# Attention with routed experts on one core: who copies the short transposes out of PSUM

**Profile.** The page is one execution under the profiler, slowest core; times in us unless marked ns, Lnnn a source line. Parts: engine busy times, 40 slices in busy tenths (PEclk is TensorE's granted clock), DMA queues, the critical chain, the costliest instruction groups (busy, mean ns, idle before and its releaser), DMA issues.

```text
span 1282.8 us, 36752 instructions
## 1 busy us (share of the span) xinstructions
PE 1231.7 (96%) x14536; PEld 917.3 (72%) x14536; DVE 975.8 (76%) x2077; ACT 897.5 (70%) x1961; POOL 661.8 (52%) x814
## 2 busy tenths in 40 slices
PE   4899999999999999999999999999999999879898
PEld 2677777777777777777777777777777777568786
DVE  5877777777777777777777777777777778778985
ACT  2677777777777777777777777777777777634343
POOL 1665555555555555555555555555555554223232
PEclk8899999999999999999999999999999999979999
DMA  7211212221112222222222212212211122000000
GB/s 194 50 47 47 51 46 48 51 50 38 39 45 51 52 51 51 52 51 51 51 51 51 51 46 49 51 43 51 51 43 38 41 50 67 2 1 17 9 17 25
DMA packets 34341, 59.89 MB, mean 47 GB/s; under 512 B 7104, under 2 KB 17408, under 8 KB 34176
## 3 DMA queue, kind: packets, MB, share of 16 engines
q1 hardware_dynamic: 29952, 55.50, 17.9%
q10 hardware_dynamic: 4224, 2.10, 0.5%
HBM read 5.15 MB, written 2.10 MB: 6 GB/s over the span
## 4 chain that ended last, share of the span: by engine, by line
PE 88%; DVE 6%; ACT 2%; issue 2%; POOL 1%; DMA 1%; SPq 0%; DVEq 0%; POOLq 0%; ACTq 0%
PE s_ps L896 30%; PE o_ps L935 19%; PE turned L910 14%; PE m_ps L864 10%; PE m_ps L855 10%; PE turned L1080 2%; PE turned L1070 1%; DVE neg_max L643 1%; DVE xT L683 1%; PE turned L1082 1%; POOL probs L392 1%; PE s_ps L1040 1%; PE s_ps L1041 1%; PE s_ps L1042 1%; DVE stats L602 1%
## 5 line engine op out<-in xcount | busy, mean ns | idle before, releaser
L643 DVE TENSOR_REDUCE neg_max<-s_ps 128x1 f32<-128x1024 f32 x512 | 621.4, 1214 | 250.4 <-PE s_ps L896 250.2
L363 POOL TENSOR_SCALAR probs<-probs,rden 128x128 f32<-128x128 f32 (+7 forms) x512 | 375.1, 745 | 466.5 <-DVE rden L660 466.5
L453 ACT COPY probsT<-turned 128x128 f32<-128x128 f32 (+7 forms) x512 | 325.1, 635 | 206.9 <-PE turned L910 205.9
L444 ACT ACTIVATE probs<-s_ps,neg_max 128x1024 f32<-128x1024 f32 (+7 forms) x512 | 380.5, 743 | 57.8 <-DVE s_ps L649 31.5
L935 PE MATMUL o_ps<-probsT,v 128*64 128x128 f32 (+1 forms) x3456 | 293.9, 308 | 0.0
L910 PEld LDWEIGHTS turned<-ident,probs 64*128 64x128 f32 x4608 | 204.4, 138 | 109.1 <-issue 70.2
L935 PEld LDWEIGHTS o_ps<-probsT,v 128*64 128x64 f32 x3456 | 212.1, 137 | 92.9 <-issue 69.3
L910 PE MATMUL turned<-ident,probs 64*128 64x64 f32 x4608 | 239.2, 227 | 4.6 <-POOL probs L363 2.8
L896 PE MATMUL s_ps<-k_high,q_high 64*128 64x512 f32 x512 | 232.8, 455 | 8.9 <-DMA k_low_swap<-k_low 7.2
L896 PE MATMUL s_ps<-k_high_swap,q_high_swap 64*128 64x512 f32 x512 | 233.0, 455 | 0.8 <-ACT probs L444 0.6
L896 PE MATMUL s_ps<-k_low_swap,q_high_swap 64*128 64x512 f32 x512 | 201.6, 394 | 0.0
(11 more groups left out here) (130 smaller groups left out, 1524.7 us busy)
## 6 DMA issues: line engine op xcount, KB each, us to landing
q_high_swap<-q_high SPq DMA_DIRECT2D x64, 256.0 KB, 3.5
q_low_swap<-q_low SPq DMA_DIRECT2D x64, 256.0 KB, 4.4
k_high_swap<-k_high SPq DMA_DIRECT2D x64, 128.0 KB, 2.2
k_low_swap<-k_low SPq DMA_DIRECT2D x64, 128.0 KB, 2.3
stream<-in_L_attn_x SPq DMA_DIRECT2D x4, 512.0 KB, 6.2
out<-wqk ACTq DMA_DIRECT2D x8, 256.0 KB, 2.3
wo<-in_L_attn_Wo SPq DMA_DIRECT2D x1, 512.0 KB, 6.9
wqk<-in_L_attn_Wq SPq DMA_DIRECT2D x1, 448.0 KB, 6.5
```

Of the source, the lines that this page charges most:

```text
L363: nc.gpsimd.tensor_scalar(pr[:, 0:(t + 1) * P], pr[:, 0:(t + 1) * P], rden[:, s % STEPS:s % STEPS + 1], 1.0, ALU.mult, ALU.mult).then_inc( ...
L444: nc.scalar.activation(probs[s % P_SLOTS][:, 0:(t + 1) * P], s_ps[k][:, 0:(t + 1) * P], ACT.Exp, bias=neg_max[:, s % STEPS:s % STEPS + 1], ...
L453: nc.scalar.copy(probsT[group % 3][:, row:row + t + 1, block % 2, :].rearrange("p j (r q) -> p r j q", r=2), turned[:, :, 0:(t + 1) * DH]. ...
L643: nc.vector.tensor_reduce(neg_max[:, s % STEPS:s % STEPS + 1], s_ps[k][:], AX.X, ALU.max, negate=True)\
```

**Old kernel.**

| | before |
|---|---|
| median of runs | 1289.28 us |
| profiled execution | 1285.01 us, span 1282.8 us |
| TensorE busy | 1231.7 us, 96% |
| VectorE busy | 975.8 us, 76% |
| ScalarE busy | 897.5 us, 70% |
| GpSimd busy | 661.8 us, 52% |
| chain that ended last | TensorE 88%, VectorE 6%, ScalarE 2% |
| ScalarE's copies `probsT<-turned` | 512, 325.1 us |

**Reference program.**

```python
h = layernorm(x)
s = einsum('bhid,bhjd->bhij', q * scale, k)          # q, k, v = h @ Wq, h @ Wkv
gm = max(s, axis=-1)
p = where(causal_mask, 0.0, exp(s - gm))
x = x + (p @ v / (sum(p) + EPS)).merge_heads() @ Wo + bo
x = x + moe(layernorm(x))                             # 8 experts, top 4, and a shared one
```

**Change tried.** The short tile's copy moves from ScalarE to VectorE, behind the short tile's mask of the next block and ahead of the addition to the residual. It is a `tensor_scalar` multiplication by 1.0 with the same source and destination. ScalarE keeps the long tile's copy at its place. (`FIRST_T` = 1 is the short tile, `SECOND_T` = 0 the long one; `t_taken[1]` is now signalled by VectorE.)

```diff
-            def take_T(block, k):
-                group, t = block // 2, tile_of(block, k)
-                row = GROUPS[group % 4][0] + 1 if k == 0 else 0
+            def take_long(block):
+                group, (short, long) = block // 2, GROUPS[block // 2 % 4]
                 at_least(sc, pv_done, group - 2)
-                sc.wait_ge(t_ready[k], block + 1)
+                sc.wait_ge(t_ready[0], block + 1)
                 nc.scalar.copy(
...
                     if block >= 2:
-                        take_T(block - 2, SECOND_T)
+                        take_long(block - 2)
                     exps(block, 0)
                     exps(block, 1)
-                    if block >= 1:
-                        take_T(block - 1, FIRST_T)
                     take_unit(n, e)
...
+            def take_short(block):
+                group, short = block // 2, GROUPS[block // 2 % 4][0]
+                at_least(dve, pv_done, group - 2)
+                dve.wait_ge(t_ready[1], block + 1)
+                nc.vector.tensor_scalar(
+                    probsT[group % 3][:, 0:short + 1, block % 2, :].rearrange("p j (r q) -> p r j q", r=2),
+                    turned[:, :, 0:(short + 1) * DH].rearrange("p r (j q) -> p r j q", q=DH), 1.0, None,
+                    ALU.mult).then_inc(t_taken[1], 1)
...
                     row_max(block, 1)
                     mask(block, 1)
+                    if block >= 1:
+                        take_short(block - 1)
                     if UNITS[e][0] == "project" and n > 0:
                         add(n - 1, UNITS[e][1])
...
             denominators(PAIRS * BLOCKS - 1)
             invert(PAIRS * BLOCKS - 1)
+            take_short(PAIRS * BLOCKS - 1)
             spread(0, TILES - TB)
```

More of the change, by code:

```diff
@@ L446, in exps @@
                                      accum_out=exp_sum[:, s % STEPS:s % STEPS + 1]).then_inc(exp_done, 1)
-            def take_T(block, k):
-                group, t = block // 2, tile_of(block, k)
-                row = GROUPS[group % 4][0] + 1 if k == 0 else 0
+            def take_long(block):
+                group, (short, long) = block // 2, GROUPS[block // 2 % 4]
                 at_least(sc, pv_done, group - 2)
-                sc.wait_ge(t_ready[k], block + 1)
+                sc.wait_ge(t_ready[0], block + 1)
                 nc.scalar.copy(
-                    probsT[group % 3][:, row:row + t + 1, block % 2, :].rearrange("p j (r q) -> p r j q", r=2),
-                    turned[:, :, 0:(t + 1) * DH].rearrange("p r (j q) -> p r j q", q=DH)).then_inc(t_taken[k], 1)
+                    probsT[group % 3][:, short + 1:short + long + 2, block % 2, :]
+                    .rearrange("p j (r q) -> p r j q", r=2),
+                    turned[:, :, 0:(long + 1) * DH].rearrange("p r (j q) -> p r j q", q=DH)).then_inc(t_taken[0], 1)
             def take_wide(m, what, c):
@@ L496, in _ @@
             end = PAIRS * BLOCKS
-            take_T(end - 2, SECOND_T)
-            take_T(end - 1, FIRST_T)
-            take_T(end - 1, SECOND_T)
+            take_long(end - 2)
+            take_long(end - 1)
             take_heads(PAIRS - 1, 1)
```

**Outcome.** The kernel now needs 0.72% more time.

The changed kernel takes 1296.17 us, the median of 7 runs (1293.62 to 1298.42); the kernel before, run beside it, 1285.70 us (1284.41 to 1289.32). The ratio is 1.0072, 95% interval 1.0051 to 1.0093. Its profiled execution has a span of 1291.6 us, 8.8 us longer than before, at the same mean granted clock of TensorE (0.983 and 0.984 of full speed). The runs of either kernel lie in two groups some 4 us apart (1284.4 to 1285.7 and 1289.2 to 1289.3 us before, 1293.6 to 1294.1 and 1298.0 to 1298.4 after, one at 1296.2), so that the medians differ by 10.5 us where each group has moved by about 9.

What follows compares the result with a forecast made beforehand. TensorE, busy for 96% of the span, was taken to set the pace. A delay of 0.2 to 0.25 us in each of 31 pairs adds 6 to 8 us, giving 1295 us, range 1284 to 1303.

Steps and rivals of the forecast that it cites:

- Nothing is gained by a freer ScalarE: ScalarE in the head-pair steps: without short copies it only waits longer before long ones; exponentials start no earlier, gain none.
- Most blocks have room for the copy: VectorE at block borders: mostly about 1 us of waiting; a 0.30 us copy usually ends before the next scores.
- the addition stands behind the copy, and the delay reaches TensorE: Third block of a pair: copy 0.30 and addition 0.68 us make the next row maximum 0.2 to 0.3 us late.
- The rival, that the modelled ends of matmuls hide slack: Behind the third block's addition: TensorE never sees the delay, about 1288 us; chance of within 0.5% was 0.45.
- The failed term: VectorE in a pair's third block: copy 0.30 plus addition 0.68 us after the transposes, freeing it at 653.41 or 653.5.
- The block behind this addition had no slack: After the third block's addition: exponential ended 657.17, next scores began 657.29; loss 0.2 to 0.25 us per pair.
- The addition in the last block of a pair costs little: Last block of a pair: the addition is delayed likewise, but about 0.2 us of slack follows it.
- The missed term: First and last pair: no separate loss was forecast; the sum had only 0.2 to 0.25 us in each of 31 pairs.
- the oversized one: Delay behind the third block's addition: 0.2 to 0.25 us in each of 31 pairs, 6 to 8 us.
- Contention: The forecast names no contention and gives it no size; its sum has only the delay behind the addition.

**Why the prediction was right in direction and total, and where its sum was wrong.**

**The main cause.** The kernel runs attention over 32 pairs of heads (the forecast's 64 steps count single heads), each in 8 blocks. On VectorE, work that was ready (the addition to the residual, in the last pair also the statistics) was put behind a copy that has to wait for TensorE. With that wait and the copy ahead of it, the queue passes the moment at which the next scores are there; row maxima and exponentials (in the last pair the denominators too) come late, and TensorE waits for them. With the addition moved ahead of the copy, the kernel took 1290.31 us instead of 1296.17; with, besides, the short copies of the first and the last pair back on ScalarE, 1285.61 us, against 1285.88 before: the whole loss is gone, within noise, while VectorE still makes 240 of the 256 copies. In the traces, from the first scores to those of the last block, the changed kernel took 8.7 us more than the one before, 1.8 more with the addition ahead, and 0.4 more with both edits.

**Nothing is gained by a freer ScalarE: right.** ScalarE's busy time fell from 897.5 to 814.7 us, and its waits for transposes grew from 205.9 to 286.4. No kernel with the copies on VectorE was measurably faster than the one before; the one that avoids all the losses ends at a ratio of 1.0002 (0.9988 to 1.0016).

**Most blocks have room for the copy, as VectorE waits there for TensorE's scores: right.** Seven of eight blocks of a regular pair kept their lengths within 0.02 us. The forecast took 0.30 us for 128 columns and 0.68 for 512 from other instructions; the copies took 0.29 and 0.69.

**In the third block of a pair the addition stands behind the copy, and the delay reaches TensorE: right; its size, 0.2 to 0.3 us per pair: wrong by a factor of two.** The row maximum comes 0.13 us late on average over the pairs (in one pair's timeline, 1.19 us behind the transposes' start instead of 1.08). The rival, that the modelled ends of matmuls hide slack and TensorE never sees the delay, did not come about: the fifth block, in which the delayed scores stand, grew by 0.12 us. The failed term is the sum of 0.30 for the copy and 0.68 for the addition: it added whole records. Queued VectorE instructions overlap in the profile. In that timeline the copy at 656.46 lasts 0.29 us, but the addition starts 0.21 after it, at 656.67; the addition lasts 0.68, but the maximum starts 0.59 after it, at 657.26. That is 0.08 and 0.09 us less than their lengths. On the other hand the copy started 0.11 us behind the recorded end of the transposes (656.46 - 656.35). So the chain from their start was 0.28 + 0.11 + 0.21 + 0.59 = 1.19 us, where the forecast had 0.28 + 0.30 + 0.68 = 1.26, or 1.35 with hand-overs. The Trainium skill, "Perfetto Trace Analysis", section "Optimizing Scalar/DVE Operations", says that the write-acknowledgement part of a profiled latency overlaps with the next instruction; these rows agree, with 0.08 and 0.09 us.

**The block behind this addition had no slack: nearly right.** About 0.07 us were free: the next scores of the short slot stood 0.12 us behind the exponential's end before, 0.05 after (medians). So the first scores start only 0.06 us late. But TensorE loses a second 0.06 behind the wait, as the step from the first to the second pair of passes grows from 0.27 to 0.33 us. Together that is 0.12 us per pair, where 0.2 to 0.25 was forecast: 31 x 0.12 = 3.7 us instead of 6 to 8. With what the other blocks lost, pairs 3 to 31 together took 4.7 us more (982.29 against 977.56).

**The addition in the last block of a pair costs little: right.** The maximum behind it is 0.36 us late, and the exponential in that block had 0.43 us to spare (0.48 us to the next scores, where 0.05 is the least seen); the forecast had taken about 0.2. The block after it grows by 0.02.

**The first and the last pair: missed.** The forecast treated all pairs alike. In the last pair VectorE also takes the statistics of 24 tiles and has hardly any idle time that a copy could fill (it was busy for 27.1 of 28.9 us before); that pair grew by 2.5 us. In the first pair it also normalises tiles. The first two pairs grew by 1.5 us, of which about 0.9 go with the copies: a kernel with no copy on VectorE, but a wait ahead of its additions, took 73.06 us there, against 74.01, and in both traces the first block ended at a granted clock of 0.50 (1.2 GHz), where the kernel before had 0.94 and took 72.56. With the short copies of the first and the last pair on ScalarE, and all else as changed, the kernel took 1293.08 us, 3.1 less; the intervals of the two overlap, but in the traces the last pair gave back 1.6 us.

That the total came so close is partly luck. The missed term and the oversized one cancelled in part, and the forecast of 1295 us, within 1.2 us of the measured 1296.17, was made against 1289.28 us. The loss itself was 8.8 us between the profiled executions and 10.5 between the medians, where 6 to 8 had been worked out.

**Contention was rightly left out of the sum.** A copy takes 1.04 ns for each further column ((692 - 292) / 384 from the means for 512 and 128 columns), and its 692 ns for 512 columns are no less than the 681 of the addition, which reads two tensors. The Trainium skill, "VectorE: DVE Perf Modes", section "Walkthrough: the 8-slice pipeline in each mode", has PSUM with one read port for VectorE, so that the mode which reads one tensor through two ports, at two results per cycle, needs its source in SBUF; these times agree. GpSimd's scalings took 745 ns on average in both kernels, so the copies did not slow them.

What stays open: in the last pair 0.5 us of loss is left even with the addition ahead of the copy and that pair's copies on ScalarE (29.41 us against 28.91), and the wait alone, without a copy, cost 0.87 there. How wait and copy share the loss of that pair is not shown.

**What to carry to other kernels.**

Idle time of an engine, summed over a kernel, isn't room for an instruction that must wait: ask at each place what stands behind it in the queue and is ready. Put ready work ahead of the waiting instruction; here that one swap gave back 5.9 of 10.5 us. Then check the stretches where the engine has extra duties (here the last pair, and less so the first), because there the same copy finds hardly any idle time, and leave the work there on the engine that has some. And before a difference of a microsecond is put down to the change, look at the granted clock of that stretch in both traces.

**What the runs showed of the hardware beyond expectation.**

- Records of VectorE instructions that queue and don't depend on each other overlap by 0.08 to 0.09 us (0.29 us of copy, next start after 0.21; 0.68 of addition, next start after 0.59). Several queued instructions must be added by their starts, not by their lengths.
- In one place a wait of TensorE cost more than its length: scores that started 0.06 us late in the fifth block ended about 0.12 late, because the step to the second pair of passes grew from 0.27 to 0.33 us, at full granted clock.
- Out of PSUM the two engines are close: 128 columns took 292 ns on VectorE and 255 on ScalarE, 512 columns 692 and 577.
- TensorE's granted clock rose at different times in executions with the same work in front: from 31.0 to 33.3 us it was 0.94 or 1.00 in some traces and 0.50 in others, and the first block of attention, which ends there, took 4.66 to 4.73 us in the former and 5.81 in the latter.
